# A post-norm decoder layer on one core: Silu of ScalarE straight from PSUM, one step more in the interleaved mixing

## The chip, the cores and the metric

The kernel runs on one core of a Trainium2 chip. The metric is device time in microseconds (us) for one execution. Five engines work side by side and meet in semaphores: TensorE (PE in the profile; its weight loads are PEld), VectorE (DVE), ScalarE (ACT), GpSimd (POOL), and SyncE (SP), which here only starts DMAs. Each engine runs its own instructions in the order in which they are written; an instruction that waits holds up all that stand behind it on its engine.

## The reference, cut to what matters

A layer over 16 x 128 tokens of 256 channels, in float32: linear attention of 16 heads of 128 channels, then a recurrence over time ("mixing"), then a mixture of eight experts and a shared one; a layer norm after each.

```python
qkv = silu(einsum('bnf,of->bno', x, w_qkv))          # per head q, k, v of 128 channels
diag_decay = where(idx >= 0, exp(-s * idx), 0.0)     # s: the head's slope
o_intra = einsum('bhmn,bhne->bhme', (q k^T) * diag_decay, v)   # o_inter carries the same decay over blocks
out = norm_w * (out * rsqrt(mean(out * out) + 1e-6))
gate = sigmoid(einsum('bnf,of->bno', x, w_gate))
x = layernorm(x + einsum('bno,fo->bnf', gate * out, w_out))
# mixing: per channel, over time (k = x, v = context; w, u per channel)
no = maximum(o, u + kt);   A = exp(o - no);      E = exp(u + kt - no)
y = (A * p + E * vt) / (A * q + E)
no2 = maximum(w + o, kt);  A2 = exp(w + o - no2); E2 = exp(kt - no2)
p, q, o = A2 * p + E2 * vt, A2 * q + E2, no2
x = layernorm(x + y)
# then top-2 routing by softmax(x @ gate_w), experts gelu(x w1 + b1) w2 + b2, plus 0.2 * the shared expert
```

## The kernel before, in words

The 2048 tokens are cut into four **groups** of 512 (four sequences of 128). The attention of a group takes eight **pairs** of heads; `it = 8 * group + pair` counts them, 32 in all. A pair is a fixed list on TensorE (`pair`, L996): values of the first two sequences into `val_ps`; scores of head 0; gate projection of head 0; output product of the previous pair's head 1 (`outs`); values of the other two sequences; query and key projection of head 1 (`proj_ps1`, `proj_ps0`); `mixes` of head 0 (scores times values, L870); gate projection of head 1; scores of head 1; query and key projection of the next pair's head 0; `mixes` of head 1; output product of head 0.

The weights and inputs are float32 split in a leading and a rest part, so a product takes three matmuls. In the first group each piece of weights is loaded raw, its leading part is copied by ScalarE (`split_lead`), the rest made by GpSimd (`split_rest`), and both are stored; SyncE queues the loads and stores in one fixed row, each behind the split that it stores. Later groups load the split weights back.

Silu is made of two engines' work: ScalarE writes tanh(x/2) (`tanh`, L1126), VectorE multiplies (tanh + 1) by x from PSUM (`scaled`, L1334) and so frees the PSUM bank for TensorE. That gives twice the Silu; the mask (L1339) takes the factors back with 0.125. The gate is (tanh + 1) times the mixed values, made by VectorE (`gate`, L1352) after ScalarE has squared the mixed values (`squares`, L1132); GpSimd adds the squares and splits the gated values (L697, L700).

The mixing of group g - 1 is threaded through the attention of group g: a list of `STEPS` (L69), of which one is done at each of four **places** in each pair, place 0 to 3, on each engine that has a share in it. A step's number sets its place: number n is at place n mod 4 of pair n div 4. The places stand on the engines so:

- TensorE: 0 after `outs` of the previous head 1, 1 after `mixes` of head 0, 2 after the scores of head 1, 3 at the pair's end.
- VectorE: 0 after mask 0, 1 after gate 0, 2 after mask 1, 3 after gate 1.
- ScalarE: 0 after the tanh of gate 0, 1 after the squares of head 0, 2 after the tanh of gate 1, 3 after the squares of head 1.
- GpSimd: 0 before the squares' sum of head 0, 1 after the split of gated 0, 2 right behind it, 3 after the split of gated 1.

The mixing steps that matter: `keep_arg_d`, `exp_args_d` (arguments of the exponentials, VectorE), two pairs of exponentials (ScalarE, L1147, L1148), `new_terms` to `num_new` (VectorE), four reciprocals in `num_kept`, `quot1` to `quot3` (VectorE, L1437), after the last of them the product `mix` on GpSimd (L667), which TensorE turns in step `mix0` and `mix1` (L897), and the softmax of the routing in `logits` (L1155). The last group's mixing runs beside the shared expert's blocks instead, at times set by the table `LATE`, with Gelu on ScalarE.

The decays of the 16 heads are Exp on ScalarE (L1232): two heads before the first pair, seven at place 1 and seven at place 2 of it.

Of the kernel before, what the change touches and what calls it, by code (L numbers as in the profile page):

```python
# [104 lines left out]
def decoder_layer(nc, xT, x, ctxT, wp, wout, norm_w, slope, mix_w, mix_u, gate_w,  # L105
                  w1, b1, w2, wd, wu, out):
    ctx = ExitStack()
    with ctx:
# [99 lines left out]
        with ExitStack() as scope:  # L208
# [9 lines left out]
            tanh_qk, q_sb, k_sb = ([sb(f"{n}{r}", [P, GT]) for r in range(2)] for n in "tanh_qk q_sb k_sb".split())  # L218
            v_sb, tanh_v = sb("v_sb", [P, GB, 2 * HD]), sb("tanh_v", [P, GB // 2, 2 * HD])
# [8 lines left out]
        with ExitStack() as scope:  # L228
# [32 lines left out]
            "proj0_free proj1_free val_done val_free score_done masked_done tanh_done mixed_done square_done "  # L261
# [64 lines left out]
        def quarter(t, q):  # L326
# [3 lines left out]
                    exp_args_d=10, new_terms=11, num=12, den=13, den_kept=14, num_kept=15, num_new=16, quot1=17, quot2=18,  # L330
# [792 lines left out]
        def _(act):  # L1123
            def tanh(n, bank, to, of, done="tanh_done"):
                act.wait_ge(s[bank + "_done"], ONE + n)
                nc.scalar.activation(to, of, ACT.Tanh, scale=0.5).then_inc(s[done], 1)  # L1126
# [7 lines left out]
            def mixing(m, at, late=False):  # L1134
# [35 lines left out]
            def pair(g, hp, mixing, split=(), ends=False, ahead=False):  # L1170
                it = g * NP + hp
                def half_values(h):

                    act.wait_ge(s["val_free"], ONE + 2 * it + h)
                    tanh(2 * it + 1 + h, "val", tanh_v[:], val_ps[:])
                half_values(0)
                tanh(3 * it + 2, "proj0", tanh_g[0][:], proj_ps[0][:], "proj0_free")
                mixing(0)
                half_values(1)
                tanh(3 * it + 2, "proj1", tanh_qk[1][:], proj_ps[1][:])  # L1180
                tanh(3 * it + 3, "proj0", tanh_qk[0][:], proj_ps[0][:])
# [13 lines left out]
                tanh(3 * it + 3, "proj1", tanh_g[1][:], proj_ps[1][:], "proj1_free")  # L1195
# [5 lines left out]
                if not ends:  # L1201
                    tanh(3 * it + 4, "proj0", tanh_qk[0][:], proj_ps[0][:])
                    tanh(3 * it + 4, "proj1", tanh_qk[1][:], proj_ps[1][:])
# [37 lines left out]
            def other_decays(place):  # L1241
                if place in (1, 2):
                    middle = NH // 2 + 1
                    decays(range(2, middle) if place == 1 else range(middle, NH))

            pair(0, 0, other_decays, PIECES)
# [78 lines left out]
        def _(dve):  # L1325
# [5 lines left out]
            def scaled(n, r, to, ps, done):  # L1331

                dve.wait_ge(s["tanh_done"], n)
                v.scalar_tensor_tensor(out=to, in0=r, scalar=1.0, in1=ps, op0=ALU.add, op1=ALU.mult).then_inc(s[done], 1)  # L1334

            def mask(it, hp, r):
                dve.wait_ge(s["score_done"], 2 * it + r + 1)

                v.scalar_tensor_tensor(  # L1339
                    out=masked[r][:].rearrange("p (b t) -> p b t", t=T), in0=score_ps[:].rearrange("p (b t) -> p b t", t=T),  # L1340
                    scalar=0.125, in1=decay[:, bass.ds(2 * hp + r, 1), :].to_broadcast([P, GB, T]),
                    op0=ALU.mult, op1=ALU.mult).then_inc(s["masked_done"], 1)
# [202 lines left out]
            for j in range(2):  # L1545
                scaled(j + 1, tanh_qk[j][:], [q_sb, k_sb][j][0][:], proj_ps[j][:], f"proj{j}_free")

# [266 lines left out]
```

## Time and profile before

| what | value |
|---|---|
| median of 3 runs (lowest to highest) | 1053.34 us (1052.71 to 1053.67) |
| profiled execution, its own time | 1055.86 us |
| span of the profile | 1054.1 us |
| attention, about | 9 to 624 us of the span |
| mean granted TensorE clock | 0.967 of full speed |

The profile is one execution. The span runs from its first to its last instruction. A timeline row has the start, the duration (of one, or of several run together, with their count), engine, line, operation, output and inputs, and in brackets the idle time of the engine before it and what ended that. A row of waits has the total, the number and the longest wait. A row of windows has, for a stretch, the busy time of each engine with its instructions, the granted clock of TensorE (1.00 is 2.4 GHz, 0.50 is 1.2 GHz), the share of the DMA engines and GB/s.

### The profile page before, as it was taken

The numbers are of one execution on the slowest core, as the hardware profiler recorded it, in microseconds if no ns is written. First come the engines' busy times: TensorE is split into PE (matmuls) and PEld (weight loads), VectorE is DVE, ScalarE is ACT, GpSimd is POOL, SyncE is SP. The second block draws the span as 40 slices with busy tenths as digits, with TensorE's granted clock in tenths as the row PEclk, the third lists the DMA queues.
The fourth block names the chain that finished last, engine by engine and source line by source line (L and its number), as shares of the span: only waits on it lengthen the run. The fifth ranks groups of instructions, "written<-read, shape, count | busy, mean of one in ns | idle before, by whom it ended". The sixth has DMA issues, their size and how long they took to land.

```text
span 1054.1 us, 18569 instructions
## 1 busy us (share of the span) xinstructions
PE 964.7 (92%) x6528; PEld 893.9 (85%) x6528; DVE 673.5 (64%) x1172; ACT 474.5 (45%) x881; POOL 530.5 (50%) x440
## 2 busy tenths in 40 slices
PE   5799999999999999999999998989699999999950
PEld 4699998987998988998878987878599999999950
DVE  3755545779766689666898667964345655666516
ACT  3454533342333342333443343735356665666523
POOL 5666663434323473322664346955535544455415
PEclk9899999999999999999999998999999999999985
DMA  7647667675355453556544531500224333333015
GB/s 226 234 150 230 218 239 229 196 237 181 111 189 161 156 182 113 166 158 213 182 146 126 187 132 37 199 27 31 81 99 138 97 116 122 104 105 108 18 56 200
DMA packets 87822, 155.48 MB, mean 147 GB/s; under 512 B 9118, under 2 KB 39106, under 8 KB 87746
## 3 DMA queue, kind: packets, MB, share of 16 engines
q1 hardware_dynamic: 81730, 136.48, 39.7%
q0 software_dynamic: 6016, 17.98, 4.8%
q8 instruction: 48, 0.79, 0.3%
q14 instruction: 28, 0.23, 0.1%
HBM read 111.81 MB, written 43.66 MB: 147 GB/s over the span
## 4 chain that ended last, share of the span: by engine, by line
PE 74%; DVE 15%; issue 3%; DMA 3%; ACT 2%; POOL 1%; SPq 0%; DVEq 0%; ACTq 0%; POOLq 0%
PE proj_ps L836 19%; PE y_ps L1044 11%; PE val_ps L848 8%; PE y_ps L883 7%; PE proj_ps L1037 7%; PE mixed_ps L870 5%; PE score_ps L860 4%; PE score_ps L1037 3%; PE mixed_ps L1037 3%; PE val_ps L1044 2%; PE turn_ps L897 2%; DVE pre L1387 1%; DVE gated L1352 1%; DVE den L1423 1%; DMA rows_in<-slot_rows 1%
## 5 line engine op out<-in xcount | busy, mean ns | idle before, releaser
L836 PE MATMUL proj_ps<-x,w_both 128*128 128x512 f32 x1152 | 298.0, 404 | 10.1 <-DVE x L1537 9.0
L836 PEld LDWEIGHTS proj_ps<-x,w_both 128*128 128x128 f32 x1152 | 210.9, 192 | 48.9 <-DVE x L1537 9.0
L697 POOL TENSOR_TENSOR sq_sum<-sq_sum,square 128x512 f32<-128x512 f32 x64 | 82.7, 1293 | 264.5 <-ACT square L1132 263.9
L678 POOL TENSOR_TENSOR w_p<-w_stage,w_p 128x512 fp32r<-128x512 f32 x72 | 102.8, 1440 | 111.0 <-ACT w_p L1160 76.3
L1044 PE MATMUL y_ps<-w_p,hid 128*128 128x256 f32 x1152 | 152.7, 284 | 1.1 <-POOL hid L678 1.1
L1044 PEld LDWEIGHTS y_ps<-w_p,hid 128*128 128x128 f32 x1152 | 148.2, 192 | 3.7 <-issue 1.5
L1650 DVE TENSOR_TENSOR hid<-full,hid 128x320 fp32r<-128x320 f32 x128 | 83.3, 661 | 92.2 <-ACT hid L1283 92.2
L1126 ACT ACTIVATE tanh_qk<-proj_ps 128x512 f32<-128x512 f32 x128 | 76.0, 597 | 108.2 <-PE proj_ps L836 108.2
L848 PE MATMUL val_ps<-w_both,x 128*128 128x256 f32 x768 | 105.7, 288 | 6.8 <-DVE v_sb L1334 6.8
L883 PE MATMUL y_ps<-wo_both,gated 128*128 128x256 f32 (+1 forms) x768 | 106.1, 288 | 3.3 <-POOL gated L700 3.3
L883 PEld LDWEIGHTS y_ps<-wo_both,gated 128*128 128x128 f32 x768 | 98.1, 190 | 8.6 <-POOL gated L700 5.0
L848 PEld LDWEIGHTS val_ps<-w_both,x 128*128 128x128 f32 x768 | 98.2, 194 | 8.3 <-DVE v_sb L1334 8.1
L700 POOL TENSOR_TENSOR gated<-gated_full,gated 128x512 fp32r<-128x512 f32 x64 | 97.1, 1517 | 8.4 <-DVE gated L1352 5.1
L1126 ACT ACTIVATE tanh_v<-val_ps 128x512 f32<-128x512 f32 x64 | 38.2, 598 | 135.8 <-PE val_ps L848 135.8
L1037 PE MATMUL proj_ps<-feed,w_p 128*128 128x320 f32 (+1 forms) x480 | 88.2, 331 | 0.0
L1334 DVE SCALAR_TENSOR_TENSOR v_sb<-tanh_v,val_ps 128x512 f32<-128x512 f32 x64 | 43.6, 681 | 68.1 <-ACT tanh_v L1126 67.7
L870 PEld LDWEIGHTS mixed_ps<-masked,v_sb 128*128 128x128 f32 x512 | 66.4, 192 | 18.3 <-DVE masked L1339 11.8
L870 PE MATMUL mixed_ps<-masked,v_sb 128*128 128x128 f32 x512 | 69.5, 279 | 8.8 <-DVE masked L1339 6.3
L1037 PEld LDWEIGHTS proj_ps<-feed,w_p 128*128 128x128 f32 x480 | 74.7, 190 | 3.3
L1334 DVE SCALAR_TENSOR_TENSOR q_sb<-tanh_qk,proj_ps 128x512 f32<-128x512 f32 x64 | 43.8, 685 | 42.4 <-ACT tanh_qk L1126 41.9
L1126 ACT ACTIVATE tanh_g<-proj_ps 128x512 f32<-128x512 f32 x64 | 38.2, 598 | 71.8 <-PE proj_ps L836 71.8
L860 PE MATMUL score_ps<-q_sb,k_sb 128*128 128x128 f32 x512 | 67.7, 275 | 0.2
(237 smaller groups left out, 1591.8 us busy)
## 6 DMA issues: line engine op xcount, KB each, us to landing
w_both<-w_parts SPq DMA_DIRECT2D x72, 512.0 KB, 4.5
w_stage<-in_w SPq DMA_DIRECT2D x36, 512.0 KB, 4.4
w_parts<-w_both SPq DMA_DIRECT2D x24, 512.0 KB, 4.8
w_both<-w_parts SPq DMA_DIRECT2D x48, 256.0 KB, 3.2
wo_both<-wo_parts SPq DMA_DIRECT2D x24, 512.0 KB, 5.3
w_stage<-in_wp SPq DMA_DIRECT2D x24, 256.0 KB, 4.8
slot_rows<-init_row POOLq DMA_DIRECT2D x8, 650.0 KB, 4.8
rows_in<-slot_rows SPq DMA_DIRECT2D x8, 650.0 KB, 4.2
```

Source lines behind the costliest of these rows:

```text
L678: g_.tensor_tensor(out=parts_[1], in0=whole, in1=parts_[0].bitcast(F32), op=ALU.subtract).then_inc(s[done], 1)
L700: g_.tensor_tensor(out=gated[r][1][:], in0=gated_full[:], in1=gated[r][0][:].bitcast(F32), op=ALU.subtract)\
L836: m = nc.tensor.matmul(proj_ps[bank][:], w_slot[i][:, a:a + HD], x_parts[g][k][:, c, :], start=(n == 0), stop=(n == len(products) - 1))
L848: m = nc.tensor.matmul(val_ps[:, b, :], x_parts[g][k][:, c, t:t + T], w_slot[i][:, a:a + 2 * HD], start=(n == 0), stop=(n == len(products) ...
L860: m = nc.tensor.matmul(score_ps[:, t], k_sb[r][:, t], q_sb[r][:, t], start=True, stop=True)
L870: m = nc.tensor.matmul(mixed_ps[:, t], v_sb[:, b, r * HD:(r + 1) * HD], masked[r][:, t], start=True, stop=True)
L883: m = nc.tensor.matmul(y_ps[:, b, :], gated[r][i][:, b * T:(b + 1) * T], w, start=False, stop=(last and i == 1), skip_group_check=True)
L1037: m = nc.tensor.matmul(to, lhs, feed[at % 2][k][:, c, cols], start=(j == 0), stop=(j == len(products) - 1))
L1044: m = nc.tensor.matmul(accs[j], hid[n % RING][i][:, j * P:(j + 1) * P], w2_p[k][:, f * C:(f + 1) * C], start=False, stop=(f == FC - 1 and ...
L1126: nc.scalar.activation(to, of, ACT.Tanh, scale=0.5).then_inc(s[done], 1)
L1334: v.scalar_tensor_tensor(out=to, in0=r, scalar=1.0, in1=ps, op0=ALU.add, op1=ALU.mult).then_inc(s[done], 1)
L1650: v.tensor_tensor(rest, full[k % 4][:, 0:cols.stop - cols.start], lead.bitcast(F32), ALU.subtract) .then_inc(s["hid_rest_e"], 1)
```

## The change

- Silu in one ScalarE instruction from PSUM to `q_sb`, `k_sb` and `v_sb`, which also frees the bank (`silu`). The 192 VectorE products, the tiles `tanh_qk` and `tanh_v` and the semaphore `tanh_done` go. The mask needs no factor and becomes a plain product. The gate keeps tanh and its form.
- The four exponentials of the mixing stand in one new step, `exps`, between `exp_args_d` and `new_terms`. Each later step has a number higher by one. In `LATE`, `exps` has time 11.
- All 14 further decays stand ahead of the first Silu.

```diff
-STEPS = ("... keep_arg exp_args keep_arg_d exp_args_d new_terms num den den_kept "
+STEPS = ("... keep_arg exp_args keep_arg_d exp_args_d exps new_terms num den den_kept "
...
-            def tanh(n, bank, to, of, done="tanh_done"):
+            def silu(n, bank, to, of):
                 act.wait_ge(s[bank + "_done"], ONE + n)
-                nc.scalar.activation(to, of, ACT.Tanh, scale=0.5).then_inc(s[done], 1)
+                nc.scalar.activation(to, of, ACT.Silu).then_inc(s[bank + "_free"], 1)
...
-                for n, (when, keep, new) in enumerate(((AT["keep_arg_d"], keep_e, new_e), (AT["new_terms"], keep_d, new_d))):
-                    if at == when:
+                if at == AT["exps"]:
+                    for n, (keep, new) in enumerate(((keep_e, new_e), (keep_d, new_d))):
                         act.wait_ge(s["args_done"], 2 * m + n + 1)
                         nc.scalar.activation(keep[:], keep[:], ACT.Exp, scale=-1.0)
                         nc.scalar.activation(new[:], new[:], ACT.Exp).then_inc(s["exps_done"], 1)
...
-                    act.wait_ge(s["val_free"], ONE + 2 * it + h)
-                    tanh(2 * it + 1 + h, "val", tanh_v[:], val_ps[:])
+                    silu(2 * it + 1 + h, "val", v_sb[:, h * GB // 2:(h + 1) * GB // 2, :], val_ps[:])
...
             decays(range(0, 2))
+            decays(range(2, NH // 2 + 1))
+            decays(range(NH // 2 + 1, NH))
             for j in range(2):
-                tanh(1, f"proj{j}", tanh_qk[j][:], proj_ps[j][:])
+                silu(1, f"proj{j}", [q_sb, k_sb][j][0][:], proj_ps[j][:])
...
-            pair(0, 0, other_decays, PIECES)
+            pair(0, 0, lambda place: None, PIECES)
...
-            def scaled(n, r, to, ps, done):
-                dve.wait_ge(s["tanh_done"], n)
-                v.scalar_tensor_tensor(out=to, in0=r, scalar=1.0, in1=ps, op0=ALU.add, op1=ALU.mult).then_inc(s[done], 1)
...
-                half_values(1)
-                scaled(6 * it + 5, tanh_qk[1][:], q_sb[1][:], proj_ps[1][:], "proj1_free")
-                scaled(6 * it + 6, tanh_qk[0][:], k_sb[1][:], proj_ps[0][:], "proj0_free")
                 gate(it, 0)
                 mixing(1)
                 mask(it, hp, 1)
                 mixing(2)
-                if not ends:
-                    scaled(6 * it + 7, tanh_qk[0][:], q_sb[0][:], proj_ps[0][:], "proj0_free")
-                    scaled(6 * it + 8, tanh_qk[1][:], k_sb[0][:], proj_ps[1][:], "proj1_free")
                 gate(it, 1)
```

Where the instructions stand. On ScalarE, pair 3 of a later group before; `top` and `new_d` are the second pair of exponentials, the first pair stands in pair 2:

```order
L1126 ACTIVATE tanh_v<-val_ps 128x512
L1125 ISA
L1126 ACTIVATE tanh_g<-proj_ps 128x512
L1147 ACTIVATE top<-top 128x1024
L1148 ACTIVATE new_d<-new_d 128x1024
L1125 REGISTER_ALU
L1126 ACTIVATE tanh_v<-val_ps 128x512
L1126 ACTIVATE tanh_qk<-proj_ps 128x512
```

The same place now:

```order
L1127 ACTIVATE v_sb<-val_ps 128x512
L1130 ISA
L1131 ACTIVATE tanh_g<-proj_ps 128x512
L1153 ACT_TABLE_LOAD
L1153 ACTIVATE keep_e<-keep_e 128x1024
L1154 ACTIVATE new_e<-new_e 128x1024
L1153 ACTIVATE top<-top 128x1024
L1154 ACTIVATE new_d<-new_d 128x1024
L1126 REGISTER_ALU
L1127 ACT_TABLE_LOAD
L1127 ACTIVATE v_sb<-val_ps 128x512
L1127 ACTIVATE q_sb<-proj_ps 128x512
```

All four exponentials and two table loads stand between the tanh of gate 0 and the Silu of the second half of the values. Silu and the gate's tanh have no load between them.

On TensorE, pair 5 of a later group before; `turn_ps<-ident,mix` is the turning of the mixing's result:

```order
L870 MATMUL mixed_ps<-masked,v_sb 128x128 [waits gated_done,val_free,masked_done]
L870 MATMUL mixed_ps<-masked,v_sb 128x128 x3
L897 MATMUL turn_ps<-ident,mix 128x128 [waits mix_done,key_copied]
L897 MATMUL turn_ps<-ident,mix 128x128 x3
L836 MATMUL proj_ps<-x,w_both 128x512 [waits proj1_free,in_g1]
L836 MATMUL proj_ps<-x,w_both 128x512 x5
L860 MATMUL score_ps<-q_sb,k_sb 128x128 [waits masked_done,proj1_free,proj0_free]
L860 MATMUL score_ps<-q_sb,k_sb 128x128 x3
L897 MATMUL turn_ps<-ident,mix 128x128 [waits mix_added]
```

The same place now:

```order
L870 MATMUL mixed_ps<-masked,v_sb 128x128 [waits gated_done,val_free,masked_done]
L870 MATMUL mixed_ps<-masked,v_sb 128x128 x3
L836 MATMUL proj_ps<-x,w_both 128x512 [waits proj1_free,in_g1]
L836 MATMUL proj_ps<-x,w_both 128x512 x5
L860 MATMUL score_ps<-q_sb,k_sb 128x128 [waits masked_done,proj1_free,proj0_free]
L860 MATMUL score_ps<-q_sb,k_sb 128x128 x3
L897 MATMUL turn_ps<-ident,mix 128x128 [waits mix_done,key_copied]
L897 MATMUL turn_ps<-ident,mix 128x128 x3
L836 MATMUL proj_ps<-x,w_both 128x512 [waits proj0_free,in_qk0]
```

The turning has moved behind the gate projection and the scores of head 1, from place 1 to place 2. The product it waits for has moved on GpSimd too, from place 0 to place 1 of the same pair. Before:

```order
L700 TENSOR_TENSOR gated<-gated_full,gated 128x512 [waits gated_done]
L667 TENSOR_TENSOR mix<-mix,keep_e 128x1024 [waits quot_done]
L697 TENSOR_TENSOR sq_sum<-sq_sum,square 128x512 [waits square_done,sq_added]
L700 TENSOR_TENSOR gated<-gated_full,gated 128x512 [waits gated_done]
L636 TENSOR_TENSOR rstd<-var_eps,half 128x4 [waits var_done]
```

and now:

```order
L697 TENSOR_TENSOR sq_sum<-sq_sum,square 128x512 [waits square_done,sq_added]
L700 TENSOR_TENSOR gated<-gated_full,gated 128x512 [waits gated_done]
L667 TENSOR_TENSOR mix<-mix,keep_e 128x1024 [waits quot_done]
L697 TENSOR_TENSOR sq_sum<-sq_sum,square 128x512 [waits square_done,sq_added]
L700 TENSOR_TENSOR gated<-gated_full,gated 128x512 [waits gated_done]
```

The product now stands behind the squares' sum and the split of head 0 of its pair.

## Rows read from the trace of the kernel before

**Rows 1.** The page: busy time, share of the span and instructions by engine.

```profile
PE 964.7 (92%) x6528; PEld 893.9 (85%) x6528; DVE 673.5 (64%) x1172; ACT 474.5 (45%) x881; POOL 530.5 (50%) x440
```

**Rows 2.** Windows: length, then PE, PEld, DVE, ACT, POOL busy, clock, DMA.

```profile
100.00:170.00 70.00, 70.00 (x464) 64.17 (x463) 36.17 (x51) 31.06 (x57) 40.94 (x36) 1.00 0.70 237
170.00:640.00 470.00, 457.30 (x3036) 412.11 (x3036) 344.21 (x571) 177.22 (x290) 205.19 (x147) 1.00 0.52 167
```

**Rows 3.** Groups by line: count, busy us, mean ns, idle before.

```profile
L1126 ACT ACTIVATE tanh_qk<-proj_ps 128x512 f32<-128x512 f32 x128 | 76.0, 597 | 108.2 <-PE proj_ps L836 108.2
...
L1334 DVE SCALAR_TENSOR_TENSOR v_sb<-tanh_v,val_ps 128x512 f32<-128x512 f32 x64 | 43.6, 681 | 68.1 <-ACT tanh_v L1126 67.7
```

**Rows 4.** Waits of TensorE: total us, times, longest.

```profile
PE val_ps L848 <- DVE v_sb L1334: 6.8, 5, 3.7
PE mixed_ps L870 <- DVE masked L1339: 6.3, 7, 1.2
...
PE y_ps L883 <- POOL gated L700: 3.3, 4, 0.9
```

**Rows 5.** Timeline, all engines, a pair without mixing (pair 7 of group 0).

```profile
159.84 1.62 PE L836 MATMUL proj_ps<-x,w_both 128*128 128x512 f32 x6
160.12 0.60 ACT L1132 ACTIVATE square<-mixed_ps 128x512 f32<-128x512 f32 x1 [0.29 <-PE mixed_ps L870]
161.35 0.68 DVE L1352 SCALAR_TENSOR_TENSOR gated<-tanh_g,mixed_ps 128x512 fp32r<-128x512 f32 x1
162.11 2.98 PE L836 MATMUL proj_ps<-x,w_both 128*128 128x512 f32 x12
164.93 1.05 PE L870 MATMUL mixed_ps<-masked,v_sb 128*128 128x128 f32 x8
```

**Rows 6.** Timeline, group 1, pair 5: last reciprocal, GpSimd's product.

```profile
266.64 1.74 DVE L1437 RECIPROCAL keep_e<-keep_e 128x256 f32<-128x256 f32 x1
268.56 2.40 POOL L667 TENSOR_TENSOR mix<-mix,keep_e 128x1024 f32<-128x1024 f32 x1 [3.19 <-DVE keep_e L1437]
```

**Rows 7.** Timeline, group 1, pair 3: gate 0's tanh and head 0's mixes.

```profile
227.43 0.60 ACT L1126 ACTIVATE tanh_g<-proj_ps 128x512 f32<-128x512 f32 x1 [1.69 <-PE proj_ps L836]
...
233.00 1.05 PE L870 MATMUL mixed_ps<-masked,v_sb 128*128 128x128 f32 x8
```

**Rows 8.** Timeline of ScalarE in the last mixing, a change of table.

```profile
660.38 1.28 ACT L1147 ACT_TABLE_LOAD   x1
661.67 1.06 ACT L1147 ACTIVATE keep_e<-keep_e 128x1024 f32<-128x1024 f32 x1
...
663.70 1.28 ACT L1282 ACT_TABLE_LOAD   x1
```

**Rows 9.** Windows after two long stalls, and of a stretch with short ones.

```profile
46.70:54.00 7.30, 7.30 (x27) 6.41 (x28) 2.51 (x4) 1.32 (x3) 0.00 (x0) 0.59 0.55 193
...
697.00:703.00 6.00, 5.67 (x28) 5.10 (x29) 3.33 (x11) 1.26 (x2) 3.57 (x4) 0.72 0.00 0
...
243.00:263.00 20.00, 17.62 (x110) 15.24 (x110) 18.77 (x21) 5.98 (x10) 7.27 (x5) 1.00 0.59 198
```

**Rows 10.** Timeline of TensorE, stalls that the windows of rows 9 go with.

```profile
46.69 2.93 PE L848 MATMUL val_ps<-w_both,x 128*128 128x256 f32 x12 [3.67 <-DVE v_sb L1334]
...
246.55 1.69 PE L883 MATMUL y_ps<-wo_both,gated 128*128 128x256 f32 x12 [0.91 <-POOL gated L700]
...
695.97 0.73 PE L1059 MATMUL y_ps<-wu_sb,low_sb 98*128 98x256 f32 x4 [3.34 <-DVE y_all L1633]
```

**Rows 11.** Timeline of the first pair: decays, a copy that waits, TensorE's restart.

```profile
10.23 0.69 ACT L1232 ACTIVATE decay<-dist,neg_slope 128x128 f32<-128x128 f32 x2 [1.32 <-DVE dist L1544]
...
28.86 0.62 ACT L1215 CAST w_both<-w_stage 128x512 fp32r<-128x512 f32 x1 [1.05 <-DMA w_stage<-in_wp]
...
29.91 2.16 ACT L1232 ACTIVATE decay<-dist,neg_slope 128x128 f32<-128x128 f32 x7
...
32.60 1.67 PE L836 MATMUL proj_ps<-x,w_both 128*128 128x512 f32 x6 [1.13 <-ACT tanh_g L1126]
```

More of the change, by code:

```diff
@@ L217, in decoder_layer @@
             decay, dist = sb("decay", [P, NH, T]), sb("dist", [P, T])
-            tanh_qk, q_sb, k_sb = ([sb(f"{n}{r}", [P, GT]) for r in range(2)] for n in "tanh_qk q_sb k_sb".split())
-            v_sb, tanh_v = sb("v_sb", [P, GB, 2 * HD]), sb("tanh_v", [P, GB // 2, 2 * HD])
+            q_sb, k_sb = ([sb(f"{n}{r}", [P, GT]) for r in range(2)] for n in "q_sb k_sb".split())
+            v_sb = sb("v_sb", [P, GB, 2 * HD])
             masked = [sb(f"masked{r}", [P, GT]) for r in range(2)]
@@ L329, in decoder_layer @@
         LATE = dict(ms=2, sum1=2, stats1=4, x1=4, key0=6, key1=6, top=6, diff=7, keep_arg=8, exp_args=9, keep_arg_d=10,
-                    exp_args_d=10, new_terms=11, num=12, den=13, den_kept=14, num_kept=15, num_new=16, quot1=17, quot2=18,
+                    exp_args_d=10, exps=11, new_terms=11, num=12, den=13, den_kept=14, num_kept=15, num_new=16, quot1=17, quot2=18,
                     quot3=19, mix0=21, mix1=21, x2=22, x2T0=24, x2T1=24, logits=25, choice=26, places=27)
@@ L1172, in half_values @@
                 def half_values(h):
-                    act.wait_ge(s["val_free"], ONE + 2 * it + h)
-                    tanh(2 * it + 1 + h, "val", tanh_v[:], val_ps[:])
+                    silu(2 * it + 1 + h, "val", v_sb[:, h * GB // 2:(h + 1) * GB // 2, :], val_ps[:])
                 half_values(0)
-                tanh(3 * it + 2, "proj0", tanh_g[0][:], proj_ps[0][:], "proj0_free")
+                tanh_gate(3 * it + 2, "proj0", tanh_g[0][:], proj_ps[0][:])
                 mixing(0)
                 half_values(1)
-                tanh(3 * it + 2, "proj1", tanh_qk[1][:], proj_ps[1][:])
-                tanh(3 * it + 3, "proj0", tanh_qk[0][:], proj_ps[0][:])
+                silu(3 * it + 2, "proj1", q_sb[1][:], proj_ps[1][:])
+                silu(3 * it + 3, "proj0", k_sb[1][:], proj_ps[0][:])
                 squares(it, 0)
@@ L1194, in pair @@
                 mixing(1)
-                tanh(3 * it + 3, "proj1", tanh_g[1][:], proj_ps[1][:], "proj1_free")
+                tanh_gate(3 * it + 3, "proj1", tanh_g[1][:], proj_ps[1][:])
                 if "qk1" in split:
@@ L1201, in pair @@
                 if not ends:
-                    tanh(3 * it + 4, "proj0", tanh_qk[0][:], proj_ps[0][:])
-                    tanh(3 * it + 4, "proj1", tanh_qk[1][:], proj_ps[1][:])
+                    silu(3 * it + 4, "proj0", q_sb[0][:], proj_ps[0][:])
+                    silu(3 * it + 4, "proj1", k_sb[0][:], proj_ps[1][:])
                 squares(it, 1)
@@ L1236, in _ @@
             decays(range(0, 2))
+            decays(range(2, NH // 2 + 1))
+            decays(range(NH // 2 + 1, NH))
             for j in range(2):
-                tanh(1, f"proj{j}", tanh_qk[j][:], proj_ps[j][:])
+                silu(1, f"proj{j}", [q_sb, k_sb][j][0][:], proj_ps[j][:])
             split_lead("qk0", 2)
             lead_wo(0, stored=False)
[L1241 to L1244, printed above, removed]
-            pair(0, 0, other_decays, PIECES)
+            pair(0, 0, lambda place: None, PIECES)
             with act.Fori(1, NP - 2) as hp:
@@ L1329, in _ @@
             link = chain.link
-            def scaled(n, r, to, ps, done):
-                dve.wait_ge(s["tanh_done"], n)
-                v.scalar_tensor_tensor(out=to, in0=r, scalar=1.0, in1=ps, op0=ALU.add, op1=ALU.mult).then_inc(s[done], 1)
             def mask(it, hp, r):
                 dve.wait_ge(s["score_done"], 2 * it + r + 1)
[L1339 to L1342, printed above, removed]
+                v.tensor_tensor(
+                    masked[r][:].rearrange("p (b t) -> p b t", t=T), score_ps[:].rearrange("p (b t) -> p b t", t=T),
+                    decay[:, bass.ds(2 * hp + r, 1), :].to_broadcast([P, GB, T]), ALU.mult).then_inc(s["masked_done"], 1)
             def gate(it, r):
@@ L1544, in _ @@
             v.tensor_scalar(dist[:], dist[:], 0.0, None, ALU.max).then_inc(s["dve_const"], 1)
-            for j in range(2):
-                scaled(j + 1, tanh_qk[j][:], [q_sb, k_sb][j][0][:], proj_ps[j][:], f"proj{j}_free")
             dve.wait_ge(s["const_ld"], 16 * 4)
```

10 lines of the change are left out of this document (5 added, 5 removed).

## The prediction

> **What bounds the kernel now.** I read the page's busy times first: TensorE works 964.7 of 1054.1 us, VectorE 673.5, ScalarE 474.5 [rows 1]. Then windows: in a stretch without mixing TensorE is busy 70.0 of 70.0 us, and in the rest of the attention 457.3 of 470 [rows 2]. So a plain pair is TensorE's own time, and work taken off VectorE there buys nothing. What can be won is the 12.7 us of stalls of that long stretch and the stalls of the first two pairs; what can be lost is any new wait of TensorE. So I read TensorE's waits next, then timelines at the places where steps move.
>
> **The products taken off VectorE.** 192 of them at 0.68 us [rows 3] are 131 us of VectorE's time. Of TensorE's waits, those for `v_sb` (6.8 us in 5 times) and for the gated values by way of GpSimd (3.3 us in 4 times) come from VectorE standing behind mixing work [rows 4]. One of each belongs to the first pairs (3.67 us [rows 10] and about 0.6) and is dealt with there; the rest, 5.8 us, should go: `v_sb` no longer passes VectorE, and each pair has 4.1 us more room on it. If that room is not enough at the heavy steps, 2.7 us of this stay, the gated part. The waits for `masked` (6.3 us) stay: gate 0, the step at place 1 and the mask follow the squares of head 0, and no removed product lies between them. In pair 4 the step there becomes `num_kept`, a little shorter than `num_new`: 0.5 us less in all. The mask as a plain product costs as before: it reads the same 128x512 from PSUM, and it is hidden wherever it was.
>
> **Silu itself.** The 192 tanh from PSUM take 0.60 us each [rows 3]; Silu takes their place one to one. Not shown is its own duration. From below, the same 0.60, since the squares of the same size take 0.60 too [rows 5]; from above, even half as much again would be hidden in a plain pair, ScalarE being busy 31 of 70 us [rows 2]. I take 0.60. A load of another table between Silu and the gate's tanh would matter, but the order of instructions has none.
>
> **The new step, first effect: the block on ScalarE.** In pair 3 of each later group the tanh of gate 0 ends at 228.0, and TensorE starts the mixes of head 0 at 233.0, 5.0 us later, without a wait [rows 7]. They need the second half of the values. In between ScalarE now has a table load (1.28), four exponentials, a table load (1.28) and the Silu (0.60). Two exponentials fill 661.67 to 663.70, 2.03 us with the overlap [rows 8], so four fill 4.0. Sum 1.28 + 4.0 + 1.28 + 0.60 = 7.2, and TensorE stalls 7.2 - 5.0 = 2.2 us. The arguments are ready in time: the second pair's exponentials start now without a wait. Three groups: 6.6 us. The other switch, for the routing's softmax, now falls to place 3; its two loads (2.6 us) and the softmax lie beside the next pair's values, scores, gate projection and output product, some 6 us of TensorE. I cost it nothing; without that cover it would be 2.6 us per group.
>
> The loads stand back to back with the exponentials, 660.38 + 1.28 = 661.66 for a next start at 661.67 [rows 8]. The Trainium skill ("ScalarE: Activation LUTs", section "What ACT_TABLE_LOAD costs") gives 1283 ns for the load and about 1380 ns of drain besides. The load agrees with the trace, the drain does not appear in it. By the page the block would be 2.76 us longer and the sum 8.3 us higher; I go by the rows.
>
> **The new step, second effect: a chain moved against TensorE.** Adding a step turns every later place by one. For nearly all of them nothing happens, but `quot3` goes from place 0 to 1 and `mix0` from place 1 to 2, in the same pair 5. Before, the last reciprocal ran early in the pair, and GpSimd's product (268.56 to 270.96) followed at 0.18 us [rows 6], well ahead of the turning. Now the reciprocal stands behind gate 0. Call the end of head 0's mixes zero, 159.84 in the plain pair [rows 5]: squares from 0.28, the gate's second product ends at 162.03, that is 2.19; reciprocal 1.74: 3.93; step to GpSimd 0.18: 4.11; product 2.40: 6.51. GpSimd's sum and split of head 0 end before that. TensorE has only the gate projection and the scores of head 1 before the turning: it is there at 162.11 - 159.84 = 2.27 [rows 5]. It stalls 6.51 - 2.27 = 4.2, with the semaphore 4.3 us. Three groups: 12.9 us. From below, were the product to start right after GpSimd's split of head 0, the stall would be some 3.6; from above 5.3, if the shared port slows the product by 1 us. `mix1` goes from place 2 to 3, far behind its adder; `x2T0`, `x2T1` and `places` get no closer to their producers.
>
> **The clock.** After the stall of 3.67 us [rows 10] the granted clock is 0.59 over 7.3 us, so 3.0 us of work are lost; after the one of 3.34 it is 0.72 over 6.0, 1.7 us lost; around those of 0.91 and about 1.2 us it stays at 1.00 [rows 9, 10]. The lower of its two levels is 1.2 GHz. The new stalls of 2.2 and 4.3 us lie on the long side. I price a fall at 1.7 after the shorter and 2.2 after the longer kind, between the two windows: 3 x 3.9 = 11.7 us. The bounds are 0 and 6 x 3.0 = 18.
>
> **The first pairs.** Two decays take 0.69 from 10.23, seven take 2.16 [rows 11]: all 16 end near 15.1 in place of 10.9, the table load follows, and the first queries and keys come near 17.4, some 1.5 us later than with tanh and product. The copies of the next weights move with them, and SyncE's row of loads and stores behind those. So the copy that waits for its load at 28.86 will be about 2 us later; the 2.16 us of decays behind it are gone; TensorE restarts near 32.3 against 32.60 [rows 11]. It will have arrived there earlier, so this becomes one stall of over 3 us, with a fall of the clock of 1.7 to 3.0. What is won is pair 1: the 3.67 and 0.6 us stalls and the 3.0 us of slow clock behind them, 7.3 in all, since `v_sb` no longer waits for VectorE's splitting of tokens. Net -5.5. Bounds: -12 (all stalls of the first two pairs gone) and +2 (a longer early stall).
>
> **After the attention.** ScalarE has two table loads fewer there. It is not what TensorE waits for, as its stalls are for VectorE [rows 10]. Nothing.
>
> **The sum.** +12.9 + 6.6 + 11.7 - 5.8 - 0.5 - 5.5 = +19.4 us on the span of 1054.1. The execution itself took 1055.86, 2.5 above the median of the runs; on the median, 1053.34 + 19.4 = 1072.7 us. Slower.
>
> **Rivals.**
> 1. The clock holds. The same waits, but the new stalls do not bring a fall: 1072.7 - 11.7 = 1061.0. For it speaks that the falls are few; against it, that stalls of this length were followed by one. Chance 0.13.
> 2. Heavier: each switch of table holds ScalarE for twice its 1.28 us, 6 x 1.28 = 7.7 more, or the falls cost 3.0 each, 6.3 more: 1079 to 1080.4. The row of the load, with the next start right behind it [rows 8], speaks against the former. Chance 0.09. The drain that the Trainium skill names ("ScalarE: Activation LUTs", section "What ACT_TABLE_LOAD costs") would be this rival.
> 3. The other side: VectorE's relief is the larger. If TensorE never waits for the product `mix`, because the reciprocals and GpSimd's work run so much earlier that the chain ends before TensorE is there, and ScalarE's block is covered by a late TensorE, only the gains remain: 1053.34 - 5.8 - 0.5 - 5.5 = 1041.5. The place is pair 5; it decides once the chain is shorter than 2.3 us after head 0's mixes, or TensorE is 4.3 us late. Against it: the chain starts at the mixes themselves, which nothing on VectorE can bring forward. Chance 0.07.
> 4. The waits come, yet about half as long and mostly without falls, and meet the gains: within 2 us of before. Chance 0.05.
>
> The forecast has 0.66. About 0.2% is what a measurement of this kernel can tell from no change. Faster 0.07, same 0.05, slower 0.88. The likeliest case by itself spans 1066 to 1079, from the clock's price and the first pairs; with rival 1 and the lower part of rival 2 the range is 1060 to 1081.
>
> **What would show it.** In the changed profile: TensorE waits for `mix` of GpSimd about 4.3 us in each of three groups, at `turn_ps`; it waits for `v_sb` from ScalarE about 2.2 us in each; the clock is at 0.50 behind both; the waits for `v_sb` from VectorE are gone and those for gated values nearly; one stall of over 3 us stands before 33 us, none near 45. A plain pair keeps its length. The prediction is wrong if the turning of `mix` does not wait, if Silu brings loads of its own, or if the early row of weight loads costs more than 2 us.

## The result: 1072.4 us, slower by 1.7%

Four runs of the changed kernel took 1071.6 to 1072.8 us, median 1072.36; four of the kernel before beside them had the median 1053.51. The ratio is 1.017, its 95% interval 1.0153 to 1.0188. The profiled execution has a span of 1071.0 us against 1054.1. The median differs by 18.9 us and the spans by 16.9: the profiled execution of the kernel before was 2.4 us above this median, that of the changed kernel 0.4 above its own.

The line of the profile after that answers to [rows 1]:

```profile
PE 966.7 (90%) x6524; PEld 897.4 (84%) x6528; DVE 542.3 (51%) x980; ACT 489.9 (46%) x892; POOL 526.1 (49%) x440
```

VectorE lost 131 us of work and the kernel became slower. TensorE is as busy as before, in a longer span. Its waits (total us, times, longest), to be held against [rows 4]:

```profile
PE turn_ps L897 <- POOL mix L667: 12.5, 3, 4.2
...
PE mixed_ps L870 <- issue: 6.7, 3, 2.2
PE mixed_ps L870 <- DVE masked L1336: 6.3, 7, 2.5
...
PE proj_ps L836 <- ACT tanh_g L1131: 4.0, 1, 4.0
PE y_ps L883 <- POOL gated L700: 2.7, 2, 2.4
...
PE score_ps L860 <- ACT q_sb L1127: 2.2, 1, 2.2
```

The first two lines are new in the pairs with mixing. Before, waits of these names stand once each elsewhere: 2.2 us at `mixed_ps` in the first pair, 0.6 us at `turn_ps` in the last mixing. The wait of `val_ps` for VectorE's `v_sb` (6.8 us before) is gone. The first line is the chain in pair 5, the second the block on ScalarE in pair 3. Both stand in the timeline of the changed kernel, group 1:

```profile
221.35 1.28 ACT L1153 ACT_TABLE_LOAD   x1
222.64 1.06 ACT L1153 ACTIVATE keep_e<-keep_e 128x1024 f32<-128x1024 f32 x1
...
225.50 1.04 ACT L1154 ACTIVATE new_d<-new_d 128x1024 f32<-128x1024 f32 x1
226.56 1.28 ACT L1127 ACT_TABLE_LOAD   x1
227.85 0.60 ACT L1127 ACTIVATE v_sb<-val_ps 128x512 f32<-128x512 f32 x1
228.55 1.13 PE L870 MATMUL mixed_ps<-masked,v_sb 128*128 128x128 f32 x8 [2.24 <-issue]
...
267.92 0.60 ACT L1137 ACTIVATE square<-mixed_ps 128x512 f32<-128x512 f32 x1 [0.29 <-PE mixed_ps L870]
...
269.92 1.75 DVE L1433 RECIPROCAL keep_e<-keep_e 128x256 f32<-128x256 f32 x1
...
271.85 2.34 POOL L667 TENSOR_TENSOR mix<-mix,keep_e 128x1024 f32<-128x1024 f32 x1 [0.40 <-DVE keep_e L1433]
...
274.33 1.05 PE L897 MATMUL turn_ps<-ident,mix 128*128 128x128 f32 x4 [4.18 <-POOL mix L667]
```

The wait called "issue" has a reader's trap in it: no releaser is named, yet TensorE's mixes begin 0.1 us after the Silu of 227.85 has ended, and that Silu is the last thing they need. In pair 5 everything follows on the squares of head 0: gate, reciprocal, GpSimd's product, turning.

Windows right behind TensorE's long waits (length, PE, PEld, DVE, ACT, POOL busy, granted clock, DMA share, GB/s):

```profile
228.50:238.50 10.00, 9.95 (x55) 9.00 (x56) 5.81 (x6) 3.92 (x7) 4.59 (x4) 0.83 0.49 156
274.00:284.00 10.00, 9.67 (x58) 8.84 (x59) 3.49 (x7) 2.24 (x4) 2.77 (x3) 0.83 0.17 54
388.50:398.50 10.00, 10.00 (x69) 9.23 (x70) 7.75 (x8) 3.90 (x8) 7.67 (x5) 1.00 0.43 141
432.00:442.00 10.00, 9.92 (x62) 9.18 (x63) 3.98 (x8) 2.39 (x4) 2.53 (x2) 0.86 0.16 55
545.70:555.70 10.00, 9.95 (x68) 9.22 (x69) 8.12 (x8) 4.43 (x8) 7.76 (x4) 1.00 0.40 137
560.30:570.30 10.00, 9.93 (x55) 9.19 (x56) 2.04 (x3) 3.15 (x6) 0.77 (x2) 0.83 0.37 124
593.30:603.30 10.00, 9.91 (x53) 8.87 (x54) 3.05 (x6) 1.79 (x3) 2.27 (x2) 0.73 0.17 54
```

The clock fell behind all three waits of 4.2 us and behind one of the three of 2.24 us. The work lost, (1 - clock) x 10, is 1.7 + 1.7 + 0 + 1.4 + 0 + 2.7 = 7.5 us for the six foreseen waits, and 1.7 for a seventh that was not foreseen, at 560.3.

Where the span grew can be read from the copy of `y_all` that ends each group's attention. It starts at 172.72, 324.88, 476.86 and 630.10 before, at 165.98, 325.95, 483.25 and 645.92 after. So the first group is 6.7 us shorter, and the three with mixing are 7.8, 5.3 and 9.4 longer. What follows is 1.1 longer; over all the kernels of this study that part took between 422.5 and 427.4, so this says nothing.

### The profile page after: what moved, and what is told of

It reads as the page before. It is cut to its first block, busy times and chain, and to the rows that moved or that the text cites. A ratio compares the mean times of both kernels' runs of the same rounds, so it can differ in the third digit from the quotient of the medians.

```text
span 1071.0 us, 18238 instructions
## 1 busy us (share of the span) xinstructions
PE 966.7 (90%) x6524; PEld 897.4 (84%) x6528; DVE 542.3 (51%) x980; ACT 489.9 (46%) x892; POOL 526.1 (49%) x440
## 4 chain that ended last, share of the span: by engine, by line
PE 77%; DVE 10%; issue 4%; DMA 3%; POOL 3%; ACT 2%; SPq 1%; DVEq 0%; ACTq 0%; POOLq 0%
PE proj_ps L836 20%; PE y_ps L1044 11%; PE y_ps L883 8%; PE val_ps L848 8%; PE proj_ps L1037 7%; PE mixed_ps L870 6%; PE score_ps L860 4%; PE score_ps L1037 4%; PE mixed_ps L1037 4%; PE val_ps L1044 2%; PE turn_ps L897 2%; DVE keep_e L1433 1%; DMA w_stage<-in_wp 1%; ACT square L1137 1%; DMA rows_in<-slot_rows 1%
## 5 line engine op out<-in xcount | busy, mean ns | idle before, releaser
L836 PE MATMUL proj_ps<-x,w_both 128*128 128x512 f32 x1152 | 300.8, 406 | 12.5 <-DVE x L1524 8.5
L1348 DVE SCALAR_TENSOR_TENSOR gated_full<-tanh_g,mixed_ps 128x512 f32<-128x512 f32 x64 | 44.0, 688 | 260.1 <-ACT square L1137 260.1
L700 POOL TENSOR_TENSOR gated<-gated_full,gated 128x512 fp32r<-128x512 f32 x64 | 94.7, 1479 | 5.0 <-DVE gated L1348 2.4
L1127 ACT ACTIVATE v_sb<-val_ps 128x512 f32<-128x512 f32 x64 | 38.3, 598 | 125.5 <-PE val_ps L848 125.5
L1127 ACT ACTIVATE q_sb<-proj_ps 128x512 f32<-128x512 f32 x64 | 38.3, 598 | 82.4 <-PE proj_ps L836 82.4
L860 PEld LDWEIGHTS score_ps<-q_sb,k_sb 128*128 128x128 f32 x512 | 65.8, 193 | 5.0 <-ACT q_sb L1127 2.3
```

The lines of the kernel that those rows point to most:

```text
L700: g_.tensor_tensor(out=gated[r][1][:], in0=gated_full[:], in1=gated[r][0][:].bitcast(F32), op=ALU.subtract)\
L836: m = nc.tensor.matmul(proj_ps[bank][:], w_slot[i][:, a:a + HD], x_parts[g][k][:, c, :], start=(n == 0), stop=(n == len(products) - 1))
L860: m = nc.tensor.matmul(score_ps[:, t], k_sb[r][:, t], q_sb[r][:, t], start=True, stop=True)
L1127: nc.scalar.activation(to, of, ACT.Silu).then_inc(s[bank + "_free"], 1)
```

## The experiments

The theory: the loss is the added step's, by way of the wait in pair 5 and the low clock behind it; the wait in pair 3 belongs to the gathered exponentials, and the gains are Silu's. The rivals put it on Silu, on the number of table loads or on the early decays. All ratios are to the kernel before, run on the same chip.

**1. One reciprocal ahead of gate 0 again.** The added step stays; the last reciprocal and GpSimd's product alone move from place 1 to place 0 of pair 5.

```
-                if at == AT["quot3"]:                                  (GpSimd's product)
+                if at == AT["quot2"]:
-   for n, when in enumerate((..., AT["quot2"], AT["quot3"])):          (VectorE's reciprocals)
+   for n, when in enumerate((..., AT["quot2"], AT["quot2"])):
```

> The changed kernel with one edit: the last quarter of the reciprocal moves from place 1 of pair 5 (behind gate 0) to place 0 beside the third quarter, and POOL's product `mix` to place 0 with it; everything else, the gathered exponentials too, stays. Theory (the chain through the reciprocal costs the time): the three waits of TensorE for POOL's mix, 12.5 us in the changed kernel, go, and with them the low clock behind them, 1.7 + 1.4 + 2.7 = 5.8 us: 1072.4 - 18.3 = 1054. Rival A (the loss lies in the ACT block and the clock falls whatever the gaps are): 1066 to 1072. Rival B (the gap goes but the clock falls in some other gap instead): 1060.

Measured: 1053.18 us, ratio 0.9985 (0.9972 to 0.9998), 19.2 below the changed kernel. The product now ends at 267.18, and the turning follows its own place without a wait:

```profile
264.78 2.40 POOL L667 TENSOR_TENSOR mix<-mix,keep_e 128x1024 f32<-128x1024 f32 x1 [4.20 <-DVE keep_e L1433]
...
270.52 0.60 PE L897 MATMUL turn_ps<-ident,mix 128*128 128x128 f32 x4
```

So the whole loss hung on one instruction of 1.7 us, and the product behind it, on the wrong side of a gate. The three waits of 2.24 us at ScalarE's block are still there.

**2. No added step.** The exponentials stay gathered, at `new_terms`.

```
-STEPS = ("... keep_arg_d exp_args_d exps new_terms ..."
+STEPS = ("... keep_arg_d exp_args_d new_terms ..."
-                if at == AT["exps"]:
+                if at == AT["new_terms"]:
```

> The changed kernel without the added step `exps`: the four exponentials stand at `new_terms`, place 0 of pair 3 as in the changed kernel, and every later step of the mixing is back at its old place. Theory: as the run with the reciprocal ahead (-18.3), and the last pair's wait for `masked` shrinks from 2.54 to 0.78 since `places` no longer stands between gate 0 and mask 1: 1072.4 - 18.3 - 1.8 = 1052. The ACT block (2.2 us three times) stays. Rival: if the exponentials now make VectorE's `new_terms` and the first gate late, 1056 or more; if the loss is Silu's or the table loads', 1072.

Measured: 1052.91 us, ratio 0.9982 (0.9967 to 0.9997). The last pair's wait is 0.78 again. The medians of experiments 1 and 2 lie 0.3 us apart, within their error, so for the rest of the shift no cost shows in them, though 1.8 us was foreseen for that wait.

**3. The exponentials in two places.** In addition to 2, two of them go back to place 2 of pair 2: 21 table loads in the attention in place of 15 (27 and 19 in the whole execution, as the last mixing splits its block too).

```
-                if at == AT["new_terms"]:
-                    for n, (keep, new) in enumerate(((keep_e, new_e), (keep_d, new_d))):
+                for n, (when, keep, new) in enumerate(((AT["keep_arg_d"], keep_e, new_e), (AT["new_terms"], keep_d, new_d))):
+                    if at == when:
```

> The changed kernel without the added step and with the exponentials in their two old places (two at place 2 of pair 2, two at place 0 of pair 3), so with 21 table loads in place of 15; Silu and the early decays stay. Theory (a block counts only for what stands out of its cover): the block at place 0 is 2 loads and 2 exponentials, 4.6 us, against a cover of about 4.4, so the wait falls from 2.24 to about 0.2 us three times, -6.1, and one fall of the clock, -1.5, goes as well: 1052 - 7.6 = 1044.5, faster than either kernel. Rival (table loads cost by their number): six more loads of 1.28 us, 1052 + 7.7 = 1060.

Measured: 1048.56 us, ratio 0.9931 (0.9905 to 0.9957): 4.3 below experiment 2 on the same chip, against 7.6 expected. The six more loads of the attention do not cost 7.7 us; the table loads count only where they stand out. The waits at `mixed_ps` are gone, but a new one of 1.2 us came in each group, 3.6 us in all, which I had not worked out and which is about the size of the shortfall. It is the end of pair 2:

```profile
215.20 1.28 ACT L1127 ACT_TABLE_LOAD   x1
216.50 0.60 ACT L1127 ACTIVATE q_sb<-proj_ps 128x512 f32<-128x512 f32 x1
...
217.47 0.60 ACT L1137 ACTIVATE square<-mixed_ps 128x512 f32<-128x512 f32 x1
...
221.39 1.70 PE L883 MATMUL y_ps<-wo_both,gated 128*128 128x256 f32 x12 [1.20 <-POOL gated L700]
```

The load back to Silu's table holds the queries and keys, the squares come behind them, and the gate and GpSimd's split behind those. Place 2 has less cover than place 0.

**4. The shift alone, in the kernel before.** An empty step is added to the kernel before; tanh, the products on VectorE, the two places of exponentials and the decays stay.

```
-STEPS = ("... keep_arg_d exp_args_d new_terms ..."
+STEPS = ("... keep_arg_d exp_args_d exps new_terms ..."
-   ... ((AT["keep_arg_d"], keep_e, new_e), (AT["new_terms"], keep_d, new_d))
+   ... ((AT["keep_arg_d"], keep_e, new_e), (AT["exps"], keep_d, new_d))
```

> The kernel before with one empty step added in its table of steps between `exp_args_d` and `new_terms`, and LATE to match; tanh and VectorE's products, the two places of the exponentials and the decays all stay as before. Theory (the shift alone makes the loss): three waits of TensorE for POOL's mix, 12.5, their low clock, 5.8, and the last pair's 1.8: 1053.5 + 20.1 = 1073.6, between 1068 and 1076. Rival (Silu, gathered exponentials or decays make the loss, the empty step nothing): 1053.5.

Measured: 1072.12 us, ratio 1.0156 (1.0128 to 1.0184). Its waits:

```profile
PE turn_ps L897 <- POOL mix L667: 12.5, 3, 4.2
...
PE mixed_ps L870 <- DVE masked L1339: 6.2, 7, 2.5
PE val_ps L848 <- DVE v_sb L1334: 6.1, 3, 3.6
```

With nothing of Silu in it, the kernel is as slow as the changed one, with the same 12.5 us. So the shift is the loss, from both sides: taken away it goes (2), or with its one reciprocal and product alone put back (1); added alone it comes (4). And the rest of the change, Silu, gathering and early decays, nets to almost nothing beside it: experiment 2 is that rest, 0.9982. It is made of gains and a loss, as experiments 3 and 7 show.

**5. The block without its table loads.** Relu stands for the mixing's four exponentials, so the values of the mixing and the routing differ. It needs no load beside Silu.

```
-   nc.scalar.activation(keep[:], keep[:], ACT.Exp, scale=-1.0)
-   nc.scalar.activation(new[:], new[:], ACT.Exp)
+   nc.scalar.activation(keep[:], keep[:], ACT.Relu, scale=-1.0)
+   nc.scalar.activation(new[:], new[:], ACT.Relu, scale=0.0, bias=1.0)
```

> The changed kernel with Relu in place of the mixing's four exponentials (so the mixing's numbers and the routing behind it are other ones); Relu is in the table that Silu uses, and the two table loads of each block are gone, while its place, its four passes over 128x1024 and the added step stay. Theory (the block stands 2.2 us out of its cover, and 2.56 us of it are loads): TensorE's wait ahead of `mixed_ps` in pair 3 goes three times, -6.7, with the one fall of the clock behind it, -1.5; the waits for POOL's mix stay: 1072.4 - 8.2 = 1064. Rival (the passes or VectorE behind them make the wait, not the loads): 1072.

Measured: 1065.33 us, ratio 1.0114 (1.0098 to 1.0129), 7.0 below the changed kernel. The same place in the timeline:

```profile
220.53 0.60 ACT L1131 ACTIVATE tanh_g<-proj_ps 128x512 f32<-128x512 f32 x1 [1.68 <-PE proj_ps L836]
221.02 1.05 ACT L1153 ACTIVATE keep_e<-keep_e 128x1024 f32<-128x1024 f32 x1
...
223.86 1.05 ACT L1154 ACTIVATE new_d<-new_d 128x1024 f32<-128x1024 f32 x1
224.81 0.59 ACT L1127 ACTIVATE v_sb<-val_ps 128x512 f32<-128x512 f32 x1
...
225.95 1.05 PE L870 MATMUL mixed_ps<-masked,v_sb 128*128 128x128 f32 x8
```

From the first pass to the Silu it takes 3.79 us here and 6.50 from the load at 221.35 in the changed kernel: the difference, 2.71, is the two loads, 2 x 1.28 and small gaps, and the wait of 2.24 is gone.

**6. Spread over VectorE's idle places.** A version meant to beat both. From 3: the first two exponentials at place 0 of pair 3, the others at place 0 of pair 4; `den_kept` and what follows one place later; three reciprocals together at place 3 of pair 4, the last at place 0 of pair 5, the table for the last group to match. `mix0` and all later steps stay where the kernel before has them.

```
-STEPS = ("... new_terms num den den_kept num_kept num_new quot1 quot2 quot3 mix0 ..."
+STEPS = ("... new_terms num den rest den_kept num_kept num_new quot1 quot3 mix0 ..."
-   ... ((AT["keep_arg_d"], keep_e, new_e), (AT["new_terms"], keep_d, new_d))
+   ... ((AT["new_terms"], keep_e, new_e), (AT["rest" if late else "den_kept"], keep_d, new_d))
-   for n, when in enumerate((AT["num_kept"], AT["quot1"], AT["quot2"], AT["quot3"])):
+   for n, when in enumerate((AT["num_kept" if late else "quot1"], AT["quot1"], AT["quot1"], AT["quot3"])):
```

> From the run with the exponentials in two places (1048.6): both pairs of exponentials now stand at place 0, the first in pair 3, the second in pair 4; den_kept, num_kept and num_new come one place later, three quarters of the reciprocal stand together at place 3 of pair 4, where VectorE idles for 10 us, and the last at place 0 of pair 5, so `mix` and all later steps keep their old places. Theory (place 0 has the longest cover, 4.4 us, place 2 less): TensorE's waits for gated at the end of pair 2, 1.2 us three times, go, and the wait for `masked` in pair 4 shrinks from 1.17 since num_kept alone stands ahead of it: 1048.6 - 3.6 - 1 = 1044. Rival (den_kept now waits for ScalarE at place 0 and makes gate 0 of pair 4 late): a new wait there of about 1 us three times, 1048 or more.

Measured: 1044.45 us, ratio 0.9902 (0.9888 to 0.9916). A repeat on another chip:

> The spread kernel once more, on the same chip as the next run, so that the two can be compared: 1044.5 again.

Measured: 1042.62 us, ratio 0.9894 (0.9871 to 0.9918). The runs of the two together spread from 1039.4 to 1047.4. The timeline of the first of them shows the use of the idle room:

```profile
242.76 1.23 DVE L1421 TENSOR_TENSOR keep_e<-top,den 128x1024 f32<-128x1024 f32 x1 [4.65 <-ACT new_d L1153]
...
253.82 4.97 DVE L1432 RECIPROCAL keep_e<-keep_e 128x256 f32<-128x256 f32 x3
...
259.25 1.74 DVE L1432 RECIPROCAL keep_e<-keep_e 128x256 f32<-128x256 f32 x1
...
261.17 2.38 POOL L667 TENSOR_TENSOR mix<-mix,keep_e 128x1024 f32<-128x1024 f32 x1 [5.81 <-DVE keep_e L1432]
```

VectorE waits 4.65 us for the exponentials, gate 0 follows at 246.76, and TensorE's wait for `masked` in pair 4 is gone. Groups 1 and 2 now take 150.05 and 149.93 us, against 152.16 and 151.98 before. Group 3, with the copies of expert weights woven in, takes 152.56, with 1.86 us left at `turn_ps`. This version beats both kernels, the one before by 1.0% and the changed one by 2.6 to 2.7%. The same spreading was not run with tanh and VectorE's products, so how much of it needs the room that Silu makes is not shown.

**7. The decays back in the first pair.** Experiment 3 with 14 of the 16 decays at places 1 and 2 of the first pair.

```
             decays(range(0, 2))
-            decays(range(2, NH // 2 + 1))
-            decays(range(NH // 2 + 1, NH))
+  pair(0, 0, other_decays, PIECES)        (seven at place 1, seven at place 2)
```

> The run with the exponentials in two places (1048.6) with one edit: 14 of the 16 decays go back to places 1 and 2 of the first pair, where the kernel before has them, with a table load ahead of the first seven and one behind the last. Theory (the early decays are paid once, 2.0 us of TensorE's wait for q_sb, and spare 2 x 3.4 us in a stretch where ScalarE's gate and values are waited for): 1048.6 - 2 + 3.4 + 1 = 1051. Rival (there ScalarE waits for weights from DMA anyway, and the decays hide in it): 1046.6.

Measured: 1050.17 us, ratio 0.9968 (0.9956 to 0.998). The first group ends at 166.53 here, at 165.39 in experiment 3: the early decays are worth 1.1 us in these two executions. The intervals of 3 and 7 touch, so the difference of the two is not certain from the times alone.

This kernel differs from the kernel before in Silu alone, as steps, exponentials and decays stand at their old places. So its 0.9968 is the worth of Silu: 0.3%, clear of the error. With the early decays it is 0.9931 (3), and gathering the exponentials gives most of that back, 0.9982 (2). The first pair has this timeline:

```profile
28.36 1.28 ACT L1236 ACT_TABLE_LOAD   x1
29.66 2.16 ACT L1236 ACTIVATE decay<-dist,neg_slope 128x128 f32<-128x128 f32 x7
31.72 0.57 ACT L1131 ACTIVATE tanh_g<-proj_ps 128x512 f32<-128x512 f32 x1
...
32.34 2.93 PE L836 MATMUL proj_ps<-x,w_both 128*128 128x512 f32 x6 [6.81 <-ACT tanh_g L1131]
```

**8. The decays behind the first squares.** The spread kernel with the 14 decays where ScalarE waits for weights.

```
-            decays(range(2, NH // 2 + 1))
-            decays(range(NH // 2 + 1, NH))
                 squares(it, 0)
+                if early:
+                    early()              (both ranges of decays, first pair only)
```

> The spread kernel with one edit: 14 of the 16 decays stand behind the first pair's first square, where ScalarE waits 2.7 and 1.7 us for weights from DMA, with a table load ahead and one behind. Theory (q_sb of the first pair no longer waits for 14 decays, 2 us earlier, and 4.4 of the 6.8 us of the block lie in waits for DMA): the gain of 2 is given back by 2.4 at the next gate: 1044.5, within 1 us either way. Rival (what follows does not depend on when the DMA lands but on the order on ScalarE, and the 2 us stay won): 1042.5. Rival (the whole block counts): 1049.

Measured: 1042.42 us, ratio 0.9888 (0.9869 to 0.9907), beside the 1042.62 of the spread kernel: no difference. The wait for `q_sb` is gone, the one for `tanh_g` is 4.39 in place of 3.47, and the first group ends at 164.80 in place of 166.34. That is 1.5 of the 2 us in these two executions, and the medians do not confirm it. The spread kernel had come out at 1042.6 on this chip, not at 1044.5, so against it the theory asked for no difference and the first rival for 2 us less: the medians go with the theory, the first group's end with that rival, and it stays open. The second rival, +4.5, is refuted.

## The prediction, step by step

The forecast was 1072.7 and the median is 1072.36, but that closeness is partly luck: four terms missed, and the misses cancel. The spans, from which the terms are read, grew by 16.9, against 19.4 foreseen.

- **The chain through the reciprocal** (+12.9): 12.5 measured, 4.18, 4.18 and 4.13. The steps stand as worked out: squares to gate to reciprocal to step to product. From the squares' start, 267.92, the product ends at 274.19, 6.27; the working had 6.23 from there.
- **The block on ScalarE** (+6.6): 6.7, 2.24 three times. Experiment 5 shows that it is the loads. By the Trainium skill ("ScalarE: Activation LUTs", section "What ACT_TABLE_LOAD costs") a drain of about 1380 ns would go with each load of 1283. The load is right. No drain appears: the exponential starts 1.29 us behind the load's start, and taking both loads out saves 2.71 us, where the estimate from that section would be 5.3.
- **The clock** (+11.7): 7.5 in the six waits. The price of a fall was about right, 1.7 against 1.7 for the shorter kind, 1.4 to 2.7 against 2.2 for the longer. The step that failed is that each wait brings one. Over all kernels it did so behind all nine waits of 4.13 to 4.18 us (changed kernel, 4, 5), and behind five of the nine of 2.24 us (changed kernel, 1, 2). So a wait of this second length may bring a fall or not, at the same instruction and with the same wait ahead: in the changed kernel in one group of three, in experiment 1 in all three, in experiment 2 in the third alone. These are the windows of groups 1 and 2 in experiment 1 and then in experiment 2:

```profile
229.10:233.60 4.50, 4.50 (x20) 3.92 (x21) 2.45 (x3) 2.07 (x4) 2.35 (x2) 0.62 0.33 126
383.05:387.55 4.50, 4.50 (x20) 3.92 (x21) 2.29 (x3) 2.00 (x4) 2.10 (x2) 0.62 0.33 128
```

```profile
228.50:233.00 4.50, 4.50 (x28) 4.02 (x29) 2.50 (x3) 2.04 (x4) 2.31 (x2) 1.00 0.37 132
381.40:385.90 4.50, 4.50 (x28) 4.03 (x29) 2.47 (x3) 2.08 (x4) 2.28 (x2) 1.00 0.45 159
```

- **The gains of VectorE's relief** (-5.8): only -3.1 came. `v_sb` waits for VectorE nowhere any more. The gated part (2.7) did not come, as the text had priced for the case that the room is not enough. It only moved: 0.34 in place of 0.91 in group 1, nothing in place of 0.89 in group 2, but 2.41 in place of 0.90 in group 3, with a fall of the clock, 1.7, behind it:

```profile
555.73 2.39 POOL L697 TENSOR_TENSOR sq_sum<-sq_sum,square 128x512 f32<-128x512 f32 x1
...
558.08 2.24 POOL L700 TENSOR_TENSOR gated<-gated_full,gated 128x512 fp32r<-128x512 f32 x1
...
560.37 2.36 PE L883 MATMUL y_ps<-wo_both,gated 128*128 128x256 f32 x12 [2.41 <-POOL gated L700]
```

  Here `den` and `den_kept` run on VectorE beside GpSimd's two operations. In experiment 6, where of the mixing nothing stands beside them, they take 1.31 and 1.27 us, and the wait is 1.13. In the kernel before they take 1.3 us each with the product of `den_kept` beside them, and there it is that product which is slow, 3.45 us against 1.23 in experiment 6. That the two engines slow each other there is argued from these durations; no run isolates it.
- **`masked`** (-0.5): -1.8 in the three pairs 4 (1.17 each became 0.58, 0.58 and 0.53), and +1.8 in the last pair, together nothing. The step that failed is the sentence that `places` gets no closer to its producers. It does not, but it got closer to a consumer. At place 1 of the last pair, thirteen small operations now stand between gate 0 and mask 1:

```profile
633.74 0.68 DVE L1348 SCALAR_TENSOR_TENSOR gated<-tanh_g,mixed_ps 128x512 fp32r<-128x512 f32 x1
634.34 0.21 DVE L1478 TENSOR_TENSOR picked<-onehot,turn_ps 128x64 f32<-128x64 f32 x1
...
636.93 0.17 DVE L1494 COPY row<-best 128x8 f32<-128x8 f32 x1
637.00 0.68 DVE L1336 TENSOR_TENSOR masked<-score_ps,decay 128x512 f32<-128x512 f32 x1
```

- **The first pairs** (-5.5): -6.7 at the end of the first group. The one stall of over 3 us came as told, 3.99 at 31.77 with a fall of 1.7 behind it, and none near 45. Three things were not in the sum. The later first queries make TensorE wait 2.17 us for `q_sb` at the scores; that the queries come later was foreseen, but no wait was priced for it. The kernel before has a wait in pair 0 that Silu takes away too: the mixes stand 2.23 us for `v_sb`, which VectorE multiplies late, and the clock is 0.83 over the 10 us behind, 1.7 lost:

```profile
24.29 0.68 DVE L1334 SCALAR_TENSOR_TENSOR v_sb<-tanh_v,val_ps 128x512 f32<-128x512 f32 x1
...
25.07 1.81 PE L870 MATMUL mixed_ps<-masked,v_sb 128*128 128x128 f32 x8 [2.23 <-issue]
```

  And about 1.5 us is not the change's: TensorE's first group of projections ends so much earlier in the profiled execution (12.79 against 14.24 for the next start). It took 4.42 us here, and 5.49 in the kernel before, but also 5.49 in experiments 1 and 6, which have Silu and the early decays as well.
- **Silu like tanh, the routing's switch, a plain pair**: 598 ns for each Silu of `v_sb`; no wait where the softmax switches tables; TensorE 65.00 busy of 65 us between 100 and 165.

The terms as measured give 12.5 + 6.7 + 7.5 + 1.7 - 3.1 - 6.7 = 18.6 us. All of them lie in the attention, whose end moved by 15.8 us, so 2.8 us of losses did not arrive there. That rest is not assigned: a slowed TensorE may need less of the small waits that follow, and those were not summed.

Rival 1 (the clock holds) is refuted by the windows. So is rival 2, by experiment 5 for the loads that cost twice, and by falls of 1.9 us in the mean for those of 3.0. Rival 4 (within 2 us of before) is refuted by the 18.9 us. Rival 3's time, 1041.5, was for waits that fail to appear; no placement of the changed kernel's steps gave that, but the spread kernel, which takes most of both away, reaches 1042.6 to 1044.5.

## What to carry to other kernels

Work interleaved by step number is coupled by its position within a pair, not by its order alone. If a step is added, list for every later step what now stands ahead of it on its engine and what stands behind it; here one reciprocal that crossed a gate, with the product behind it, cost 19 us in 1072, and moving the two back, with everything else left alone, returned them. Relief of an engine off the path pays little by itself: Silu alone takes 131 us of work off VectorE and gave 0.3%. With the early decays, three reciprocals in VectorE's empty place and two short blocks on ScalarE it came to 1.0%.

The Trainium skill says to gather the functions of one table set ("ScalarE: Activation LUTs", section "Table sets: the hidden batching unit"). Here the opposite is faster: with the mixing's exponentials in two places the attention has 21 loads and the kernel took 1048.6 us, with them in one place that sticks out of its cover 15 loads and 1052.9. Gathering saves ScalarE's time; what counts is what stands out beside TensorE.

## What the runs showed of the hardware

- Silu shares a table with tanh and Relu, but not with Exp: there is no load between Silu and the gate's tanh, one of 1.28 us on each side of the exponentials, none with Relu. Exp and tanh share one too: in experiment 7 the gate's tanh at 31.72 follows the decays without a load. So the kernel before loads a table at its start, and then none up to 623.74 us, the end of the attention; it was Silu that brought the switches in.
- Waits of TensorE of 4.13 to 4.18 us were followed by the lower clock nine times in nine, of 2.24 us five times in nine, and the other waits of 2.1 to 2.8 us in the attention, over all kernels here, five times in twelve. One of 1.86 us in group 3 of the spread kernel was followed by a granted clock of 0.66 over 4.5 us in one execution and of 1.00 in another. Behind the waits of 1.1 to 1.4 us in the attention the clock stayed at 1.00. The runs of experiment 2 range from 1049.5 to 1053.9 us. Falls that come or not, at 1.7 us each, would make such a spread; that this is its cause was not tested.
